# DeepFM scoring on one core: transposes one chunk ahead of the products, and table columns copied as bytes

### What does this kernel compute?

```python
idx = x + OFFSETS[None, :]
sv = sigmoid(sparse_var * 15.0);  sv = where(sv > 0.001, sv, 0.0)
embed_x = emb_table[idx] * sv
trans = einsum('bfi,foi->bfo', embed_x, Wt) + bt
sum_f = trans.sum(axis=1)
fm = 0.5 * sum(sum_f * sum_f - (trans * trans).sum(axis=1), axis=-1, keepdims=True)
lin = lin_table[idx].sum(axis=1) + lin_bias
h = embed_x.reshape(B, -1)
for W, b, g, be in ((W1, b1, g1, be1), (W2, b2, g2, be2), (W3, b3, g3, be3)):
    h = relu((h @ W + b) * (BN_INV * g) + be)          # 2496 -> 400 -> 400 -> 400
return sigmoid(squeeze(lin + fm + h @ Wout + bout, axis=1))
```

### What was edited?

PE transposes chunk c + 1 before it multiplies chunk c, and chunk 0 of the next tile before the last product of this one; DVE's list is reordered to match, with each `scale_x` one chunk earlier. The wait for `col_summed` moves from the transposes of chunk 1 to its product, and the small product for the last field's linear weight goes to another PSUM bank. The column indices are turned into byte addresses once, at the start, and each column is copied as four bytes from the address in the register.

```diff
+        col_sb = sb("col_sb", [P, COLS])
         rx_sb = sb("rx_sb", [P, (TILES + 2) * F], I32)
...
+        col_bytes = col_sb[:, :].bitcast(U8)
...
+        def lin_bank(t, buf):
+            return x_ps[buf][:, CP - 1, 0:HIS] if isinstance(t, int) and t == TILES - 1 else zT_ps[:, 0, 0:HIS]
...
-            def tile(body, u):
+            def tile(body, u, next_body, next_u):
                 t, slot = body * BODY + u, u % 2
-                transpose_rows(body, u, 0)
+                transpose_rows(body, u, 1)
                 multiply(t, slot, 0)
-                transpose_rows(body, u, 1)
                 transpose_z(t - 1, 0)
+                transpose_rows(body, u, 2)
                 multiply(t, slot, 1)
-                transpose_rows(body, u, 2)
                 hidden(t - 1, 0)
+                transpose_rows(body, u, 3)
                 multiply(t, slot, 2)
-                transpose_rows(body, u, 3)
                 transpose_z(t - 1, 1)
+                transpose_rows(body, u, 4)
                 multiply(t, slot, 3)
-                transpose_rows(body, u, 4)
                 hidden(t - 1, 1)
+                transpose_rows(next_body, next_u, 0)
                 multiply(t, slot, 4)
...
-                    at = dve.snap(reg, donate=True, min_val=0, max_val=COLS - 1)
-                    last = nc.vector.tensor_copy(col_rows[:, s:s + 1], col_sb[:, bass.ds(at, 1)])
+                    first = dve.snap(reg, donate=True, min_val=COL_BASE, max_val=COL_BASE + (COLS - 1) * WORD)
+                    last = nc.vector.tensor_copy(col_rows[:, s:s + 1].bitcast(U8), col_bytes[:, bass.ds(first - COL_BASE, WORD)])
...
             def tile(t, nth, slot, next_nth):
                 name = f"col{slot}"
-                scale_x(t, slot, 0)
                 leave(t - 1, 1 - slot, CHUNKS - 1)
                 affine_1(t - 1, 1 - slot)
+                scale_x(t, slot, 1)
                 copy_columns(name + "c", nth, slot, 2)
-                scale_x(t, slot, 1)
                 leave(t, slot, 0)
+                scale_x(t, slot, 2)
+                relu(t - 1, 0)
                 match_keys(t, nth, slot)
-                relu(t - 1, 0)
                 copy_columns(name + "d", nth, slot, 3)
-                scale_x(t, slot, 2)
                 leave(t, slot, 1)
+                scale_x(t, slot, 3)
+                affine_2(t - 1)
                 copy_columns(name + "e", nth, slot, 4)
-                affine_2(t - 1)
                 copy_columns(name + "f", nth, slot, 5)
-                scale_x(t, slot, 3)
                 leave(t, slot, 2)
+                scale_x(t, slot, 4)
+                relu(t - 1, 1)
                 copy_columns(name + "g", nth, slot, 6)
-                relu(t - 1, 1)
                 copy_columns(name + "h", nth, slot, 7)
                 scale_columns(t, slot)
-                scale_x(t, slot, 4)
                 leave(t, slot, 3)
+                scale_x(t + 1, 1 - slot, 0)
                 copy_columns(name + "a", next_nth, 1 - slot, 0)
                 finish(t - 1, 1 - slot)
                 copy_columns(name + "b", next_nth, 1 - slot, 1)
```

More of the change, by code:

```diff
@@ L42 @@
 ROW_BYTES = 4 * EW
+WORD = 4
+COL_BASE = 16512
 COL_GROUP = 16
@@ L111, in deepfm_kernel @@
         stage = [[stages[STAGES * q + s:STAGES * q + s + 1, :] for s in range(STAGES)] for q in range(2)]
-        col_sb = sb("col_sb", [P, COLS])
         col_lin_sb = sb("col_lin_sb", [P, LO_PASSES, HIS])
@@ L360, in transpose_rows @@
                 bank = x_ps[(slot * CHUNKS + c) % 2]
-                if c == 1 and not (isinstance(body, int) and body == 0 and u == 0):
-                    pe.wait_ge(col_summed, (body * BODY + u) * 2)
                 for j in range(row_pairs(c)):
@@ L373, in multiply @@
                     pe.wait_ge(q_summed, t * CHUNKS + c - 1)
+                if c == 1 and not first:
+                    pe.wait_ge(col_summed, t * 2)
                 if c == CHUNKS - 1:
@@ L376, in multiply @@
                     for n in range(LO_PASSES):
-                        nc.tensor.matmul(x_ps[buf][:, CP - 1, 0:HIS], one_hot[:, n, :], col_lin_sb[:, n, :],
+                        nc.tensor.matmul(lin_bank(t, buf), one_hot[:, n, :], col_lin_sb[:, n, :],
                                          start=(n == 0), stop=(n == LO_PASSES - 1))
@@ L472, in _ @@
             gram()
+            transpose_rows(0, 0, 0)
+            pe.wait_ge(gram_ready, 1 + CHUNKS)
             for c in range(CHUNKS):
-                transpose_rows(0, 0, c)
-                if c == 0:
-                    pe.wait_ge(gram_ready, 1 + CHUNKS)
+                if c < CHUNKS - 1:
+                    transpose_rows(0, 0, c + 1)
+                else:
+                    transpose_rows(0, 1, 0)
+                    pe.wait_ge(col_lin_in, 16)
                 pe.wait_ge(w1_in[c], 16)
-                if c == CHUNKS - 1:
-                    pe.wait_ge(col_lin_in, 16)
                 multiply(0, 0, c, first=True)
@@ L482, in _ @@
             with pe.Fori(0, BODIES - 1) as i:
-                for u in range(1, BODY):
-                    tile(i, u)
-                tile(i + 1, 0)
+                for u in range(1, BODY - 1):
+                    tile(i, u, i, u + 1)
+                tile(i, BODY - 1, i + 1, 0)
+                tile(i + 1, 0, i + 1, 1)
             for u in range(1, BODY - 1):
-                tile(BODIES - 1, u)
+                tile(BODIES - 1, u, BODIES - 1, u + 1)
             last_tile(BODIES - 1, BODY - 1)
@@ L551, in sum_q @@
                     dve.wait_ge(hi_copied, t + 1)
-                    nc.vector.scalar_tensor_tensor(x_ps[buf][:, CP - 1, 0:HIS], hi_iota_sb[:, :], hi_now[:, slot:slot + 1],
-                                                   x_ps[buf][:, CP - 1, 0:HIS], ALU.is_equal, ALU.mult,
+                    nc.vector.scalar_tensor_tensor(lin_bank(t, buf), hi_iota_sb[:, :], hi_now[:, slot:slot + 1],
+                                                   lin_bank(t, buf), ALU.is_equal, ALU.mult,
                                                    accum_out=parts[:, slot, COL_LIN:COL_LIN + 1]).then_inc(col_summed, 1)
@@ L695, in _ @@
             nc.vector.scalar_tensor_tensor(col_first[:, :], col_key[:, 1, :], -float(COLS), col_raw[:, :], ALU.mult,
-                                           ALU.add).then_inc(col_keys_ready, 2)
+                                           ALU.add).then_inc(col_step, 1)
+            dve.wait_ge(col_step, 2)
+            nc.vector.tensor_scalar(col_first[:, :], col_first[:, :], float(WORD), float(COL_BASE), ALU.mult,
+                                    ALU.add).then_inc(col_keys_ready, 2)
             dve.sem_inc(col_freed, 2)
@@ L751, in _ @@
                                     ALU.arith_shift_right).then_inc(col_step, 1)
-            dve.wait_ge(col_step, 2)
+            dve.wait_ge(col_step, 3)
             nc.vector.tensor_copy(hi_all[:, :], hi_raw[:, :]).then_inc(col_step, 1)
[L754 to L764, removed]
+            dve.wait_ge(col_step, 4)
+            scale_x(0, 0, 0)
+            scale_x(0, 0, 1)
+            for c in range(CHUNKS - 1):
+                leave(0, 0, c)
+                if c < CHUNKS - 2:
+                    scale_x(0, 0, c + 2)
+            dve.wait_ge(col_in, 32)
+            for g in range(COL_GROUPS):
+                copy_columns(f"first{g}", 0, 0, g)
+            match_keys(0, 0, 0)
+            scale_columns(0, 0)
+            scale_x(1, 1, 0)
             for g in range(COL_AHEAD):
```

### What did one profiled run look like?

The page is one execution under the profiler, slowest core; times in us unless marked ns, Lnnn a source line. Parts: engine busy times, 40 slices in busy tenths (PEclk is TensorE's granted clock), DMA queues, the critical chain, the costliest instruction groups (busy, mean ns, idle before and its releaser), DMA issues.

```text
span 5974.7 us, 139570 instructions
## 1 busy us (share of the span) xinstructions
PE 4259.8 (71%) x16396; PEld 2604.6 (44%) x16396; DVE 3835.7 (64%) x22820; ACT 1.9 (0%) x3; POOL 4400.0 (74%) x4664
## 2 busy tenths in 40 slices
PE   4776777767777777676777767776777777777777
PEld 3443444444444444444444444444444444444444
DVE  3665676666666666666666666766666666666666
ACT  0000000000000000000000000000000000000000
POOL 7777777777777777777777777777777777777773
PEclk7888898888888888888888888988889888888888
DMA  5222222222222222222222222222222222222220
GB/s 158 30 33 32 31 33 33 33 32 32 33 32 32 32 32 33 33 32 31 32 34 32 32 31 33 33 33 32 31 34 33 32 32 32 32 32 33 32 32 16
DMA packets 228322, 209.47 MB, mean 35 GB/s; under 512 B 130228, under 2 KB 152084, under 8 KB 226772
## 3 DMA queue, kind: packets, MB, share of 16 engines
q0 software_dynamic: 149120, 155.38, 16.9%
q1 hardware_dynamic: 49088, 29.58, 5.5%
q10 hardware_dynamic: 28948, 13.74, 4.2%
HBM read 197.90 MB, written 0.39 MB: 33 GB/s over the span
## 4 chain that ended last, share of the span: by engine, by line
SPq 40%; ACTq 18%; issue 17%; DMA 11%; DVE 8%; PE 4%; DVEq 3%; ACT 0%
SPq L265 30%; ACTq L265 15%; DMA rows<-hw_table 10%; SPq L260 8%; ACTq L260 4%; DVE col_rows L513 3%; DVEq L510 2%; PE h_ps L382 2%; DVE xT L500 1%; DVE q_ps L543 1%; PE y_ps L399 1%; PE x_ps L366 1%; DVE y_ps L580 1%; DVE y_ps L582 1%; PE q_ps L384 0%
## 5 line engine op out<-in xcount | busy, mean ns | idle before, releaser
L328 POOL DMA_INDIRECT rows<-table,index x4660 | 4399.8, 944 | 1499.8 <-issue 1382.6
L382 PE MATMUL h_ps<-w_sb,xT 128*128 128x465 f32 x5120 | 2699.0, 611 | 991.6 <-DVE xT L500 989.9
L513 DVE COPY col_rows<-col_sb 128x1 f32 x16384 | 1931.5, 154 | 1002.1 <-issue 994.1
L384 PEld LDWEIGHTS q_ps<-wt_sb,xT 128*128 128x128 f32 x5120 | 1049.1, 205 | 1159.4 <-issue 1159.4
L382 PEld LDWEIGHTS h_ps<-w_sb,xT 128*128 128x128 f32 x5120 | 856.6, 208 | 1123.0 <-issue 651.7
L384 PE MATMUL q_ps<-wt_sb,xT 128*128 128x128 f32 x5120 | 1040.8, 287 | 0.0
L500 DVE TENSOR_TENSOR xT<-x_ps,gate_sb 128x512 f32<-128x512 f32 (+1 forms) x640 | 425.6, 665 | 855.8 <-PE x_ps L366 639.1
L399 PE MATMUL y_ps<-w_sb,hT 100*128 100x400 f32 x2048 | 841.6, 560 | 18.5 <-DVE hT L597 17.2
L366 PE MATMUL x_ps<-const_sb,rows 128*128 128x128 f32 x2432 | 391.1, 283 | 642.9 <-DMA rows<-hw_table 642.9
L366 PEld LDWEIGHTS x_ps<-const_sb,rows 128*128 128x128 f32 x2432 | 293.5, 146 | 655.1 <-DMA rows<-hw_table 592.7
L399 PEld LDWEIGHTS y_ps<-w_sb,hT 100*128 100x128 f32 x2048 | 418.9, 215 | 307.4 <-issue 92.9
(11 more groups left out here) (78 smaller groups left out, 805.0 us busy)
## 6 DMA issues: line engine op xcount, KB each, us to landing
rows<-hw_table ACTq DMA_DIRECT2D x13056, 0.3 KB
rows<-hw_table SPq DMA_DIRECT2D x13056, 0.3 KB
rows<-table,index POOLq DMA_INDIRECT x4660, 3.4
keys<-col_keys SPq DMA_DIRECT2D x128, 128.0 KB
col_sb<-col_table ACTq DMA_DIRECT2D x1, 6500.0 KB, 35.6
w_sb<-w SPq DMA_DIRECT2D x5, 928.0 KB, 40.0
rx_sb<-rx SPq DMA_DIRECT2D x1, 2457.0 KB, 43.5
col_stage<-col_index SPq DMA_DIRECT2D x128, 0.5 KB
```

Of the source, the lines that this page charges most:

```text
L328: pool.indirect_dma_start(rows[:, slot, f // 2, f % 2 * EW:(f % 2 + 1) * EW], None, table, bass.IndirectOffsetOnAxis(ap=index[:, slot, f:f ...
L382: nc.tensor.matmul(h_ps[slot][:, 0:H2], xT[:, buf, j, :], w1_sb[:, k, :], start=(k == 0), stop=(k == PAIRS - 1))
L384: last = nc.tensor.matmul(q_ps[buf][:, j, :], xT[:, buf, j, :], wt_sb[:, k, :], start=True, stop=True)
L513: last = nc.vector.tensor_copy(col_rows[:, s:s + 1], col_sb[:, bass.ds(at, 1)])
```

### How fast was the old version?

| | before |
|---|---|
| median of 3 runs | 5979.52 us (5978.73 to 5982.88) |
| the profiled execution's own time | 5976.53 us |
| its span | 5974.7 us |
| busy PE / weight loads / DVE / GpSimd | 71% / 44% / 64% / 74% |
| PE waited for DVE's scaled chunk at L382 | 989.9 us |
| PE waited for row-by-row fetches at L366 | 642.9 us |
| DVE column copies at L513 | 1931.5 us busy, 1002.1 us idle ahead of them |
| chain that ended last | SyncE queue 40%, ScalarE queue 18%, issue 17%, DMA 11%, DVE 8%, PE 4% |

### Did it help?

The kernel now needs 0.92% less time.

| | before | after |
|---|---|---|
| median | 5980.64 us (4 runs) | 5923.76 us (4 runs) |
| ratio, 95% interval | | 0.9908 (0.9893 to 0.9923) |
| span of the profiled execution | 5974.7 us | 5925.6 us |
| end of GpSimd's last gather | 5900.0 us | 5876.9 us |
| from there to the end | 74.7 us | 48.7 us |

The kernel became 0.9% faster, some 57 us. In the profiled executions the last gather ends 23 us sooner, and what follows it is 26 us shorter; together that is the difference of the spans, 49 us.

What follows compares the result with a forecast made beforehand. GpSimd's gathers, 5,824 us, were taken to cap any gain; about +150 us over 35 to 40 rounds, less 15 to 30 us at the end, was put near +110 us: 6,085 us expected, between 5,895 and 6,170.

Steps and rivals of the forecast that it cites:

- the sum: Whole kernel: about +150 us from the rounds, less 15 to 30 us at the end, put near +110 us.
- GpSimd's gathers cap the gain: GpSimd: 4,660 gathers make 5,824 us almost without a break; waits for DVE's indices add only some 75 us.
- The end after the last gather: Last two tiles, after GpSimd's last gather: faster copies shorten them by 15 to 30 us.
- a copy gets cheaper by fewer register steps: DVE's column copies: a group costs 1.09 + 1.87 us, estimated at 1.5 to 2.2 us as bytes.
- the new order makes the stretch longer: From late rows' landing to the tile's last index: 13.7 us before, 3 to 6 us more after.
- these 3 to 6 us come on top of each of 35 to 40 rounds: Loop of row-by-row fetches: the longer stretch delays every round in full, about +150 us.
- a rigid loop: Fetch loop: a later start is added in full to each round; fetches begun later would cost 190 to 240 us.
- The way to the other side: Tile with late rows: cheaper copies, early transposes keep its last index no later; GpSimd's waits nearly vanish, end shortens: 5,890 us.

Runs made afterwards that it cites:

- the eight kernels: The kernel before, the kernel after the whole change, and the six follow-up kernels that each alter part of either; medians from 5920.15 to 6009.03 us.

### Why was the prediction wrong?

The main cause of the measured 57 us is the register step that the ready addresses take away ahead of each of the 16,384 column copies. With the byte copies alone, in the old order, the kernel took 5920.15 us against 5975.32, a ratio of 0.9905, where the whole change has 0.9908. With byte copies whose address was still worked out from an index it took 5973.04 us against 5974.43, a ratio of 1.0000. A column is started every 71 ns instead of every 115, and 128 columns for each tile make 5.6 us of DVE's time. The gain has two parts. In the profiled executions GpSimd's last gather ended 23 us sooner, and what followed it took 26 us less. The byte copies alone brought 35 and 20 us; the order alone ended the gathers 32 us later and took 5 us from the end.

A slowdown of some 105 us was forecast, to 6,085 us. That the stated range (5,895 to 6,170 us) holds the measured 5923.76 us is no merit of the sum, which pointed the other way.

- That GpSimd's gathers cap the gain was right. Its waits for indices fell from 113.4 to 49.9 us, and what is left lies in the first tiles: of the 730.0 us that sixteen tiles take in the whole change GpSimd waits 0.2. The end after the last gather was forecast 15 to 30 us shorter and was 26 us shorter (74.7 to 48.7).
- That a copy gets cheaper by fewer register steps was foreseen too. A group of sixteen copies with its register load was put at 1.5 to 2.2 us instead of 2.96, and one that stands alone took 2.27. But the sum counted this only behind the landing of late rows and in the last two tiles.
- That the new order makes the stretch longer from the landing of late rows (those fetched row by row) to the tile's last index, on which the next fetches wait, was right, and so was the size: 14.8 to 19.5 us in the mean, where 3 to 6 us more were forecast.
- The step that failed: that these 3 to 6 us come on top of each of 35 to 40 rounds, about 150 us. A round is three tiles, two long ones with two fields fetched row by row and a short one with one such field. It grew by 1.1 us (138.3 to 139.4). The fetches that start later are issued faster and land sooner: the two long tiles took the queue 100.8 us instead of 103.5, and their landing followed 0.8 us closer. That this is a property of the fetches, and not of the order, was shown in the kernel before with only the start of the fetches put one index later: they began 6.9 us later, what lay between start and landing fell from 120.2 to 114.2 us, and the kernel lost 35 us instead of the 190 to 240 that a rigid loop gives. The order alone lost 27 us (ratio 1.0044) with a stretch that was 6.7 us longer.
- What the sum had left out: the loop of sixteen tiles has five rounds and one tile whose rows are there already, and which goes at the pace of PE and DVE. It fell from 42.4 to 33.1 us. Five rounds at 1.1 us more and this tile at 9.3 less make 3.8 us less in sixteen tiles, and 733.9 to 730.0 was measured. So it is the sixteen tiles together that count, and not the round: in the kernel before, too, GpSimd waited once in sixteen tiles (6.8 us) and not in every round.
- A slip without weight: by its own terms the sum, 150 us less 15 to 30, is 120 to 135 us and not 110.
- The way to the other side that the prediction named had the right direction and half of the reason: GpSimd's waits in the steady part did vanish and the end did shorten, but the last index of a tile with late rows comes later behind their landing than before, not sooner. The kernel took 34 us more than its 5,890: waits of some 27 us in the first tiles stayed, and the gathers took 21 us longer.

The order itself bought nothing that can be measured. It costs 27 us with the old copies. With the cheap copies both orders run at the pace of the gathers (GpSimd waits 0.7 us in sixteen tiles with the old order and 0.2 with the new), although PE waits 486 us for scaled chunks with the old and 23 us with the new. Two things stay open. A gather takes 944 to 951 ns in the eight kernels, 944 before and 949 after, and why was not tried. And PE hardly waits for gathered rows (5.3 us in all with the new order, nothing with the old), while the chain that ended last still runs through the row-by-row fetches, so it is not shown how their loop comes to the gathers' pace.

### What carries over to other kernels?

Before a delay is charged to every round of a loop, ask whether the transfers in it queue up: where work already issued is still landing, a later start can be paid back in large part by a faster issue and an earlier landing, and only a run that moves the start alone tells how much. Add up the whole loop and not one round of it: find the stretches that wait for no transfer, since a cheaper engine is worth most there, and the engine that hardly waits, since it ends the gain. For tiny operations at addresses from registers, store the addresses so that no register has to be worked on between two of them.

### What did the runs show of the hardware?

A copy of one column took longer as four bytes than as one float (197 to 202 ns against 154), and yet set no pace: copies started 115 ns apart with a register step of 46 ns between them, whichever the type, and 71 ns apart, as bytes, without it. The Trainium skill (VectorE: DVE Perf Modes, The DRAIN you can't avoid) says that the next operation does not start until the pipe of the one before is empty, and then that one which is not held starts earlier. The trace agrees with the second: operations of 197 ns start 71 ns apart and overlap.

In the kernel before, issuing 128 row transfers took SyncE 48.2 to 53.1 us in the mean of a tile's place among the sixteen, and in each of the five pairs of long tiles the second took longer than the first. The tile that took 53.1 us took 48.6 when only the start of the fetches was put some 7 us later. That transfers still queued slow the issue fits these times; the queue itself was not seen.
